# The second attention of a four-layer image network: its projections moved into the attention's own block

## Chip, cores and metric

The kernel runs on the 8 cores of one Trainium2 chip. Each core runs the same program on its own data, without talking to the others. The metric is the device time of the slowest core in microseconds (us); lower is better.

## What is computed

The input x is (2, 64, 64, 256) in float32. Four layers follow one another: a triangle attention with a feed-forward part, a self-attention over all 4096 pixels, a second self-attention with a channel attention beside it, and a deformable 3x3 convolution. The change touches the third layer, which is, cut to what matters:

```python
q = x @ Wq + bq; k = x @ Wk + bk; v = x @ Wv + bv            # 16, 16, 256 channels, 4096 pixels
pos_out = softmax(q @ k.T / 4) @ v
cq = x @ Wcq + bcq; ck = x @ Wck + bck; cv = x @ Wcv + bcv   # 16 channels each
chan_out = (softmax(ck.T @ cq / 4) applied to cv) @ Wp + bp
x = x + pos_out + chan_out
```

Every core needs K and V of all 4096 pixels of its image, but only the outputs of its own window: 22 rows of 64 pixels, that is 1408 pixels, 11 subtiles of 128.

## The kernel before

Each stage is a block: five instruction streams (SP, TensorE as PE, ScalarE as ACT, VectorE as DVE, GpSimd as POOL), written out by hand and in order, that wait for each other by semaphores. Between two blocks all engines meet. The stages are the triangle part (two blocks), `attention1` (the second layer), `project2` (the projections of the third layer), the `window` attention (the third layer), and the sampling with the convolution. A branch behind it ("rest") is only taken when the convolution reaches outside the window.

Precision is kept by splitting. A matmul in fp32 goes through the array as two instructions in the trace, each slow; fp32r goes as one. So an operand is split into `hi` (rounded to fp32r) and `lo` (the remainder), and a product is three fp32r matmuls: hi*hi, hi*lo, lo*hi. For the scores, K and Q have only 32 rows each, so the parts are stacked: K holds (hi, lo, hi), Q holds (hi, hi, lo), 96 rows, plus two rows for the negative maximum of each query. One matmul with 96 or 98 rows gives the score at full precision.

`project2` goes over 32 tiles of 128 pixels (lines 1403 to 1502). PE turns a tile (L1440, two transposes), multiplies it in fp32 with the 96 columns of `w_t` for q, k and cv (L1451) and with six fp32r matmuls of 288 columns for V, cq and ck (L1460). ACT copies the turned tile (L1471), rounds it (L1474) and adds the bias to q, k, cv (L1483); DVE makes the remainder (L1490) and adds the bias to V (L1501) and to cq, ck (L1502). SP stores q, k, cv in `qkc` and V in `v`, both in DRAM (L1428, L1430).

`attention` (from L864) then reads all of that back. Before the loop, "units" run: 32 matmuls of queries against keys, 512 columns each (L1020), whose maxima DVE reduces (L1175), and two "turn" units that put the negative maxima into Q (L1027, L1188). K, Q and V are split from their loaded copies by ACT, DVE and POOL (L1124, L1235, L1101, L1165, L1107, L1288). The channel attention runs between: 32 small matmuls (L1043), a softmax, a matmul that forms the mix (L1051), and four "channel" units (L1033) whose results DVE adds to x (L1197). Then comes the loop over 3 query tiles of 4, 4 and 3 subtiles, with 32 steps of 128 keys in each: scores (L1038), two exponentials on ACT (L1154, L1155), the remainder on DVE (L1265), and for each subtile three fp32r matmuls of 256 or 258 columns against V (L1085, L1087, L1089). The units of the next tile, its channel units among them, are spread over the steps of the running one.

## Time and profile before

| | us |
|---|---|
| median of 3 runs | 1807.51 (1806.35 to 1894.72) |
| time of the profiled execution | 1806.99 |
| its span on the slowest core (core 1) | 1805.1 |
| spans of the eight cores | 1777.4 to 1805.1 |
| PE busy | 1593.9, 88% |
| DVE, ACT, POOL busy | 1226.6, 932.7, 726.1 |

The span goes from the first to the last instruction of the slowest core; about 2 us lie around it. In the views, "L1020" is a line of the kernel before, PEld is the load of weights, an "x4" behind a row is a count of instructions, and the granted clock is TensorE's: 1.00 is 2.4 GHz, 0.50 is 1.2 GHz.

### The profile page before, as it was taken

The numbers are of one execution on the slowest core, as the hardware profiler recorded it, in microseconds if no ns is written. First come the engines' busy times: TensorE is split into PE (matmuls) and PEld (weight loads), VectorE is DVE, ScalarE is ACT, GpSimd is POOL, SyncE is SP. The second block draws the span as 40 slices with busy tenths as digits, with TensorE's granted clock in tenths as the row PEclk, the third lists the DMA queues.
The fourth block names the chain that finished last, engine by engine and source line by source line (L and its number), as shares of the span: only waits on it lengthen the run. The fifth ranks groups of instructions, "written<-read, shape, count | busy, mean of one in ns | idle before, by whom it ended". The sixth has DMA issues, their size and how long they took to land. (4 is left out here: it accounts for less than half of the span.)

```text
span 1805.1 us, 42909 instructions; the slowest of 8 cores (1777.4 to 1805.1 us)
## 1 busy us (share of the span) xinstructions
PE 1593.9 (88%) x17493; PEld 1398.1 (77%) x17493; DVE 1226.6 (68%) x1831; ACT 932.7 (52%) x2161; POOL 726.1 (40%) x324
## 2 busy tenths in 40 slices
PE   6996799999999999858999999999986899965674
PEld 5883588888888888737999999999975699943453
DVE  2337788888888888456687778767444777426564
ACT  3665255555555555445655655665655555623342
POOL 1002898898888888333310110111001600015552
PEclk9998799999999999968999999999988699976888
DMA  3236311111111110036300000000047202247773
GB/s 77 66 68 209 79 35 34 48 48 33 43 45 43 39 48 24 24 106 217 101 1 26 26 14 13 26 26 1 13 124 184 69 1 70 59 131 239 259 255 116
DMA packets 104592, 137.05 MB, mean 76 GB/s; under 512 B 19475, under 2 KB 85093, under 8 KB 104389
## 3 DMA queue, kind: packets, MB, share of 16 engines
q1 hardware_dynamic: 91413, 86.90, 17.3%
q0 software_dynamic: 12976, 47.32, 8.0%
q8 instruction: 142, 2.33, 0.5%
q14 instruction: 61, 0.50, 0.1%
HBM read 86.99 MB, written 47.19 MB: 74 GB/s over the span
## 5 line engine op out<-in xcount | busy, mean ns | idle before, releaser
L831 POOL TENSOR_TENSOR W_pool<-V,v 128x2048 f32<-128x2048 f32 x96 | 492.2, 5218 | 86.7 <-PE psum L564 58.1
L807 DVE TENSOR_TENSOR W<-V,psum 128x2048 f32<-128x2048 f32 x160 | 401.6, 2563 | 6.5 <-ACT v L687 6.5
L1085 PE MATMUL psum<-attention_V_hi,attention_e_hi 128*128 128x258 f32 x1024 | 294.0, 287 | 5.0 <-DVE attention_y L1222 4.0
L1089 PE MATMUL psum<-attention_V_hi,attention_e_lo 128*128 128x258 f32 x1024 | 289.9, 283 | 0.0
L1087 PE MATMUL psum<-attention_V_lo,attention_e_hi 128*128 128x256 f32 x1024 | 288.3, 282 | 0.0
L1265 DVE TENSOR_TENSOR attention_e_lo<-attention_e,attention_e_hi 128x512 fp32r<-128x512 f32 x256 | 185.5, 728 | 111.3 <-ACT attention_e_hi L1155 110.8
L1154 ACT ACTIVATE attention_e<-psum 128x512 f32<-128x512 f32 x256 | 153.0, 598 | 185.7 <-PE psum L1038 185.4
L1085 PEld LDWEIGHTS psum<-attention_V_hi,attention_e_hi 128*128 128x128 f32 x1024 | 194.4, 190 | 17.2 <-issue 6.0
L1087 PEld LDWEIGHTS psum<-attention_V_lo,attention_e_hi 128*128 128x128 f32 x1024 | 195.0, 190 | 9.8
L1089 PEld LDWEIGHTS psum<-attention_V_hi,attention_e_lo 128*128 128x128 f32 x1024 | 194.3, 190 | 0.0
L564 PE MATMUL psum<-W,att 128*32 128x256 f32 x2560 | 180.1, 402 | 4.9 <-DVE W L807 4.8
L1175 DVE TENSOR_REDUCE attention_tops<-psum 128x1 f32<-128x512 f32 x256 | 163.8, 686 | 26.6 <-PE psum L1020 26.3
L1311 POOL TENSOR_TENSOR attention_x_in<-attention_x_in,attention_gain_row 128x256 f32<-128x256 f32 x32 | 33.8, 1056 | 364.9 <-DVE attention_e_lo L1265 364.9
L1155 ACT ACTIVATE attention_e_hi<-psum 128x512 fp32r<-128x512 f32 x256 | 151.9, 593 | 0.0
L564 PEld LDWEIGHTS psum<-W,att 128*32 128x32 f32 x2560 | 129.0, 183 | 22.7 <-issue 14.4
L752 ACT ACTIVATE o<-psum,inverse_sums 128x256 f32<-128x256 f32 x256 | 118.1, 535 | 7.1 <-PE psum L564 7.0
L1911 DVE SCALAR_TENSOR_TENSOR dcn_blend<-dcn_pix,weight,dcn_blend 128x256 f32<-128x256 f32 x216 | 97.8, 510 | 33.3 <-issue 14.4
L1968 PE MATMUL psum<-dcn_w,dcn_bT 128*128 128x256 f32 x288 | 95.4, 463 | 26.7 <-issue 17.7
L564 PE MATMUL psum<-W_pool,att 128*32 128x256 f32 x1536 | 109.3, 391 | 4.9 <-POOL W_pool L831 4.9
L673 ACT ACTIVATE OT<-psum 128x64 f32<-128x64 f32 x128 | 28.7, 224 | 162.8 <-PE psum L577 161.4
L1038 PE MATMUL psum<-attention_Q,attention_K 98*128 98x512 f32 x256 | 102.7, 402 | 4.4 <-ACT attention_e_hi L1155 3.8
L1085 PE MATMUL psum<-window_V_hi,window_e_hi 128*128 128x258 f32 x352 | 101.0, 287 | 1.7 <-DVE window_e_lo L1265 1.3
(244 smaller groups left out, 3264.3 us busy)
## 6 DMA issues: line engine op xcount, KB each, us to landing
corners_dram<-attention_zeros SPq DMA_DIRECT2D x20, 512.0 KB
e_dram<-S SPq DMA_DIRECT2D x16, 512.0 KB, 5.8
att<-e_dram SPq DMA_DIRECT2D x64, 128.0 KB, 2.8
x_in<-in_x_dram SPq DMA_DIRECT2D x32, 128.0 KB, 2.1
x_in<-in_x_dram SPq DMA_DIRECT2D x64, 64.0 KB, 2.7
x_row<-in_x_dram SPq DMA_DIRECT2D x32, 128.0 KB, 2.1
x_dram<-xn SPq DMA_DIRECT2D x32, 128.0 KB, 2.0
h_dram<-h_out SPq DMA_DIRECT2D x32, 128.0 KB
```

What stands on the lines that cost most here:

```text
L564: m_ = nc.tensor.matmul(psum[32 * q:32 * q + QUAD * HEADS, SUMS[c % 2], g * C:(g + 1) * C], heads[:, :, c * LC + l], slot[:, l, :], start= ...
L752: m_ = nc.scalar.activation(o[:, n % 2, g * C:(g + 1) * C], psum[:, SUMS[n % 2], g * C:(g + 1) * C], ACT.Copy, scale=inverse[:, s, c, g:g ...
L807: nc.vector.tensor_tensor(W[:, w % WS], V2[:, c * LC:(c + 1) * LC, :], psum[:, V1[s % 2], None, a * C:(a + 1) * C].broadcast_to([P, LC, C] ...
L831: nc.gpsimd.tensor_tensor(W_pool[:, w % WP], V2[:, c * LC:(c + 1) * LC, :], v1[:, s % 2, a, None, :].broadcast_to([P, LC, C]), ALU.mult).t ...
L1038: nc.tensor.matmul(psum[:, 4 + k % 2, at], K[:, k * P:(k + 1) * P], Q[:, t % 2, at], start=True, stop=True).then_inc(scored, 1)
L1085: nc.tensor.matmul(psum[:, j, 0:C + 2], e_hi[:, k % RING, part], V_hi[:, k, :], start=first, stop=False)
L1087: nc.tensor.matmul(psum[:, j, 0:C], e_hi[:, k % RING, part], V_lo[:, k, :], start=False, stop=False)
L1089: m = nc.tensor.matmul(psum[:, j, 0:C + 2], e_lo[:, k % RING, part], V_hi[:, k, :], start=False, stop=final)
L1154: nc.scalar.activation(e[:, k % RING, at], psum[:, 4 + k % 2, at], ACT.Exp, scale=scale)
L1155: nc.scalar.activation(e_hi[:, k % RING, at], psum[:, 4 + k % 2, at], ACT.Exp, scale=scale).then_inc(raised, 1)
L1175: nc.vector.tensor_reduce(tops[:, j, c:c + 1], psum[:, bank, :], AX.X, ALU.max).then_inc(unit_free, 1)
L1265: nc.vector.tensor_tensor(e_lo[:, k % RING, at], e[:, k % RING, at], e_hi[:, k % RING, at].bitcast(F32), ALU.subtract).then_inc(split, 1)
```

## The change

`project2` and the window attention become one block, `window_attention`. K, Q and V of the third layer no longer go through DRAM:

- Pixels are taken in 16 pairs of tiles, 256 pixels each. The first three pairs are loaded by SP at the end of `attention1` (`prefetch`), so before the new block begins.
- `w_k` has the weights of k three times and those of cv (112 columns), `w_q` those of q three times. One fp32 product of 256 columns gives the three stacked copies of K in one PSUM bank; a second one gives Q, and runs only for the first 6 of the 16 pairs, which hold the window. ACT writes all three copies rounded, with the bias; DVE writes over the copy that has to be the remainder, straight from PSUM. Q has room for all three query tiles.
- ACT writes `V_hi` and DVE `V_lo` straight from PSUM. The bias of V is added to the mix row instead. The remainder of the turned pixels (`xT_lo`) moves from DVE to POOL.
- From the third pair on, two max units of the first query tile follow each pair; 28 of 32 lie there. The small channel matmuls lie there too, two per pair.
- The channel units of a query tile move into that tile's own loop, steps 23 to 26, as fp32 matmuls with 33 rows (`cvT`, `mix`) in place of split fp32r ones; the unit that forms the mix runs at step 2 of the first tile.
- `project2` and `attention` remain for the branch that is not taken. `attention1` writes into the `y` that the third layer uses.

```diff
+                    if prefetch and t == LAST:
+                        for u in range(2):
+                            sp.wait_ge(stored[u], 16 * len(range(u, LAST - 1, 2)))
+                        prefetch(sp)
...
+    def load_pairs(self, sp):
+        for p in range(PREFETCH):
+            sp.dma_start(self.x_in[:, p], self.x2_dram[p * PW:(p + 1) * PW, :].rearrange("(j p) c -> p j c", p=P)).then_inc(self.pairs_loaded, 16)
...
+    SPAN_AT, SPAN = 7, 16
+    CHANNEL_AT, TURN_AT, MIX_AT = 23, MT - 4, 2
...
+        K = sb("K", [3 * D + 2, HW], F32R)
+        Q = sb("Q", [3 * D + 2, COUNT * QT], F32R)
+        V_hi, V_lo = sb("V_hi", [P, MT, C + 2], F32R), sb("V_lo", [P, MT, C], F32R)
...
+                for p in range(PROJ_PAIRS - XS):
+                    sp.wait_ge(transposed, p + 1)
+                    load_pair(p + XS)
+                load(0)
...
+                def projections(p):
+                    pe.wait_ge(xT_copied, p + 1)
+                    wait(pe, k_ready, p)
+                    wait(pe, cv_copied, min(p, WINDOW_PAIRS))
+                    wait(pe, q_ready, min(p, WINDOW_PAIRS))
+                    for k in range(KC):
+                        m = nc.tensor.matmul(psum[0:3 * D + CR, 2, 0:PW], w_k[:, k, :], xT[:, p % 2, k, :],
+                                             start=(k == 0), stop=(k == KC - 1))
+                    if p < WINDOW_PAIRS:
+                        for k in range(KC):
+                            m = nc.tensor.matmul(psum[0:3 * D, 2, PW:2 * PW], w_q[:, k, :], xT[:, p % 2, k, :],
+                                                 start=(k == 0), stop=(k == KC - 1))
+                    m.then_inc(projected, 1)
...
+                def mix_scores(p):
+                    for s in (2 * p, 2 * p + 1):
+                        pe.wait_ge(v_read, 2 * (s + 1))
+                        m = nc.tensor.matmul(psum[0:CR, 3, 0:CR], cqk[:, s, CR:2 * CR], cqk[:, s, 0:CR],
+                                             start=(s == 0), stop=(s == TILES - 1))
...
+                transposes(0)
+                for p in range(PROJ_PAIRS):
+                    if p + 1 < PROJ_PAIRS:
+                        transposes(p + 1)
+                    projections(p)
+                    if p == 0:
+                        pe.wait_ge(w_split, 1)
+                    values(2 * p)
+                    values(2 * p + 1)
+                    if p > 0:
+                        mix_scores(p - 1)
+                    if p >= 2:
+                        c, half = divmod(p - 2, 2)
+                        if half == 0:
+                            pe.wait_ge(k_ready, 2 * c + 2)
+                            pe.wait_ge(q_ready, 2)
+                        for n in range(c * SUB + 2 * half, c * SUB + 2 * half + 2):
+                            unit(("max", 0, n))
+                mix_scores(PROJ_PAIRS - 1)
+                pe.wait_ge(k_ready, PROJ_PAIRS)
+                for n in range(FIRST_UNITS - SUB, FIRST_UNITS):
+                    unit(("max", 0, n))
+                for h in range(2):
+                    unit(("turn", 0, h))
...
+                def turned(p):
+                    act.wait_ge(transposed, p + 1)
+                    wait(act, projected, p - 1)
+                    wait(act, xT_split, p - 1)
+                    nc.scalar.activation(xT[:, p % 2].rearrange("p k n -> p (k n)"), psum[:, p % 2, :], ACT.Copy).then_inc(xT_copied, 1)
+                    act.wait_ge(xT_copied, p + 1)
+                    wait(act, v_done, 2 * (p - 1))
+                    nc.scalar.activation(xT_hi[:, p % 2], xT[:, p % 2], ACT.Copy).then_inc(xT_raised, 1)
+                def high(p):
+                    cols = slice(p * PW, (p + 1) * PW)
+                    act.wait_ge(projected, p + 1)
+                    nc.scalar.activation(K[0:3 * D, cols], psum[0:3 * D, 2, 0:PW], ACT.Identity, bias=b_k[0:3 * D, :]).then_inc(k_hi, 1)
+                    if p < WINDOW_PAIRS:
+                        nc.scalar.activation(Q[0:3 * D, cols], psum[0:3 * D, 2, PW:2 * PW], ACT.Identity, bias=b_q[:]).then_inc(q_hi, 1)
+                        nc.scalar.activation(cvT[0:CR, cols], psum[3 * D:3 * D + CR, 2, 0:PW], ACT.Identity,
+                                             bias=b_k[3 * D:3 * D + CR, :]).then_inc(cv_copied, 1)
+                def v_high(s):
+                    act.wait_ge(v_done, s + 1)
+                    nc.scalar.activation(V_hi[:, s, 0:C], psum[:, 4 + s % 2, 0:C], ACT.Copy).then_inc(v_hi, 1)
...
+                turned(0)
+                nc.scalar.activation(w_hi[:], w_m[:], ACT.Copy).then_inc(w_raised, 1)
+                for p in range(PROJ_PAIRS):
+                    if p + 1 < PROJ_PAIRS:
+                        turned(p + 1)
+                    if p == 0:
+                        act.wait_ge(cv_cleared, 2)
+                    high(p)
+                    v_high(2 * p)
+                    v_high(2 * p + 1)
...
+                def low(p):
+                    cols = slice(p * PW, (p + 1) * PW)
+                    dve.wait_ge(k_hi, p + 1)
+                    if p < WINDOW_PAIRS:
+                        dve.wait_ge(q_hi, p + 1)
+                        dve.wait_ge(cv_copied, p + 1)
+                    nc.vector.scalar_tensor_tensor(out=K[D:2 * D, cols], in0=psum[D:2 * D, 2, 0:PW], scalar=b_k[D:2 * D, :],
+                                                   in1=K[D:2 * D, cols].bitcast(F32), op0=ALU.add, op1=ALU.subtract).then_inc(k_ready, 1)
+                    if p < WINDOW_PAIRS:
+                        nc.vector.scalar_tensor_tensor(out=Q[2 * D:3 * D, cols], in0=psum[2 * D:3 * D, 2, PW:2 * PW],
+                                                       scalar=b_q[2 * D:3 * D, :], in1=Q[2 * D:3 * D, cols].bitcast(F32),
+                                                       op0=ALU.add, op1=ALU.subtract).then_inc(q_ready, 1)
+                def v_low(s):
+                    dve.wait_ge(v_hi, s + 1)
+                    nc.vector.tensor_tensor(V_lo[:, s, :], psum[:, 4 + s % 2, 0:C], V_hi[:, s, 0:C].bitcast(F32),
+                                            ALU.subtract).then_inc(v_read, 1)
...
+                for p in range(PROJ_PAIRS):
+                    low(p)
+                    v_low(2 * p)
+                    v_low(2 * p + 1)
+                    if p >= 2:
+                        c, half = divmod(p - 2, 2)
+                        for n in range(c * SUB + 2 * half, c * SUB + 2 * half + 2):
+                            unit(("max", 0, n))
+                dve.wait_ge(mix_scored, 1)
+                nc.vector.tensor_reduce(mix_top[:], psum[0:CR, 3, 0:CR], AX.X, ALU.max).then_inc(mix_steps, 1)
+                dve.wait_ge(mix_steps, 2)
+                nc.vector.tensor_scalar(mix_low[:], mix_top[:], -scale, None, ALU.mult).then_inc(mix_steps, 1)
+                for n in range(FIRST_UNITS - SUB, FIRST_UNITS):
+                    unit(("max", 0, n))
+                for h in range(2):
+                    unit(("turn", 0, h))
...
+                def x_low(p):
+                    pool.wait_ge(xT_raised, p + 1)
+                    wait(pool, v_done, 2 * (p - 1))
+                    nc.gpsimd.tensor_tensor(xT_lo[:, p % 2], xT[:, p % 2], xT_hi[:, p % 2].bitcast(F32),
+                                            ALU.subtract).then_inc(xT_split, 1)
...
+        projection = wq2, bq, wk2, bk, wv, bv, wcq, bcq, wck, bck, wcv, bcv, wp, bp
+        with ExitStack() as kept:
+            constants = WindowConstants(nc, kept, x2, *projection)
+            with nc.cleanup_on_exit():
+                fg_rows = fg.rearrange("d y x -> d (y x)")
+                attention(nc, chip, "attention1", range(NT), fg_rows[0:D], fg_rows[D:2 * D], pixels(h), pixels(x1), 1.0, gamma,
+                          None, None, store_x2, clear_rest, constants, y=y, affine=(g_out, be_out), prefetch=constants.load_pairs)
+            with nc.cleanup_on_exit():
+                window_attention(nc, chip, constants, x2, y, store, offset_constants)
```

ACT before, from the next to last step of `project2` (one step has the first three rows; p_ names are project2's) to the start of the window part:

```order
L1471 ACTIVATE p_xT<-psum 128x256
L1474 ACTIVATE p_xT_hi<-p_xT 128x256
L1483 ACTIVATE p_t_out<-psum,p_b_t 96x128
L1471 ACTIVATE p_xT<-psum 128x256
L1474 ACTIVATE p_xT_hi<-p_xT 128x256
L1483 ACTIVATE p_t_out<-psum,p_b_t 96x128 x2
L1414 UNCONDITIONAL_BRANCH
L1095 UNCONDITIONAL_BRANCH
L1120 ACTIVATE window_e<-ones 128x1
L1124 ACTIVATE window_K<-window_k_raw 32x1024 x2
L1101 ACTIVATE window_Q<-window_q_raw 32x512 x2
L1124 ACTIVATE window_K<-window_k_raw 32x1024 x6
```

ACT now, one of the first six pairs (256 pixels) and the start of the next:

```order
L1875 ACTIVATE window_xT<-psum 128x512
L1878 ACTIVATE window_xT_hi<-window_xT 128x512
L1884 ACTIVATE window_K<-psum,w_b_k 96x256
L1886 ACTIVATE window_Q<-psum,w_b_q 96x256
L1887 ACTIVATE window_cvT<-psum,w_b_k 16x256
L1892 ACTIVATE window_V_hi<-psum 128x256 x2
L1875 ACTIVATE window_xT<-psum 128x512
```

One copy and one rounding now serve 256 pixels, the three results of the projection are read straight into K, Q and cvT, and V_hi follows in the same pair; nothing is loaded back.

PE before, from the end of `project2` to the first scores of the loop (L1038):

```order
L1460 MATMUL psum<-p_w_hi,p_xT_lo 128x288
L1414 UNCONDITIONAL_BRANCH
L1012 UNCONDITIONAL_BRANCH
L1043 MATMUL psum<-channel_qk 16x16 x32
L1020 MATMUL psum<-window_K,window_Q 128x512 x12
L1051 MATMUL psum<-channel_wp,channel_attn 16x256
L1020 MATMUL psum<-window_K,window_Q 128x512 x20
L1033 MATMUL psum<-window_MIX,window_CV 128x256 x4
L1027 MATMUL psum<-ident,window_minus 2x128 x4
L1038 MATMUL psum<-window_Q,window_K 128x512 x3
```

PE now, from the last values of the last pair to the same scores (L1803):

```order
L1762 MATMUL psum<-window_w_lo,window_xT_hi 128x288
L1762 MATMUL psum<-window_w_hi,window_xT_lo 128x288
L1770 MATMUL psum<-window_cqk 16x16 x2
L1783 MATMUL psum<-window_K,window_Q 128x512 x2
L1770 MATMUL psum<-window_cqk 16x16 x2
L1783 MATMUL psum<-window_K,window_Q 128x512 x4
L1789 MATMUL psum<-ident,window_minus 2x128 x4
L1803 MATMUL psum<-window_Q,window_K 128x512 x3
```

The 32 max units in a row have become 4, the channel units and the mix have left this place, and no block boundary stands between.

## Rows read from the trace of the kernel before

**Rows 1.** Stretches: us, PE, PEld, DVE, ACT, POOL busy (x), granted clock, DMA share, GB/s
```profile
1318.50:1423.20 104.70, 73.25 (x492) 59.99 (x491) 61.59 (x159) 55.02 (x129) 22.57 (x19) 0.76 0.58 160
...
1423.20:1592.10 168.90, 166.26 (x1223) 157.82 (x1223) 107.65 (x186) 102.47 (x203) 12.68 (x13) 0.98 0.14 37
```

**Rows 2.** Timeline, end of attention1 to project2: start us, us, engine line op
```profile
1318.32 0.28 PE L1089 MATMUL psum<-attention_V_hi,attention_e_lo 128*128 128x258 f32 x1
...
1320.92 0.36 SPq L1992 DMA_DIRECT2D x_dram<-attention_y  x1
...
1324.99 3.08 SPq L1418 DMA_DIRECT2D p_x_in<-x_dram  x5
```

**Rows 3.** Timeline, a step of project2 and the start of the next
```profile
1341.12 0.38 PE L1440 MATMUL psum<-ident,p_x_in 128*128 128x128 f32 x2
...
1341.34 0.60 PE L1451 MATMUL psum<-p_xT,p_w_t 128*96 128x128 f32 x4
...
1341.70 0.38 PE L1460 MATMUL psum<-p_w_hi,p_xT_hi 128*128 128x288 f32 x1
...
1342.44 0.29 PE L1460 MATMUL psum<-p_w_hi,p_xT_lo 128*128 128x288 f32 x1
...
1342.58 0.38 PE L1440 MATMUL psum<-ident,p_x_in 128*128 128x128 f32 x2
```

**Rows 4.** Stretches of 4 us, columns as in Rows 1 (clock before DMA share)
```profile
1324.00:1328.00 4.00, 0.97 (x4) 0.58 (x4) 0.76 (x1) 0.93 (x2) 0.00 (x0) 0.50 0.45 129
...
1332.00:1336.00 4.00, 4.00 (x36) 4.00 (x35) 2.62 (x9) 2.85 (x9) 0.00 (x0) 1.00 0.66 185
...
1380.00:1384.00 4.00, 1.18 (x45) 1.21 (x46) 0.15 (x3) 0.20 (x1) 1.22 (x1) 0.80 0.30 97
...
1404.00:1408.00 4.00, 4.00 (x10) 2.19 (x9) 4.00 (x8) 0.65 (x3) 3.68 (x5) 0.50 0.17 25
...
1428.00:1432.00 4.00, 4.00 (x26) 3.87 (x25) 1.81 (x2) 2.14 (x5) 3.81 (x5) 0.73 0.01 2
```

**Rows 5.** Timeline, start of the window part to its first scores
```profile
1382.78 0.32 SPq L980 DMA_DIRECT2D window_k_raw<-qkc_dram  x1
...
1393.27 1.19 PE L1020 MATMUL psum<-window_K,window_Q 96*128 96x512 f32 x2 [8.59 <-DVE window_Q L1165]
...
1407.81 11.42 DVE L1175 TENSOR_REDUCE window_tops<-psum 128x1 f32<-128x512 f32 x19
...
1419.27 0.19 DVE L1178 TENSOR_REDUCE window_top<-window_tops 128x4 f32<-128x32 f32 x1
...
1422.34 0.75 DVE L1188 CAST window_Q<-psum 2x256 fp32r<-2x256 f32 x2
...
1423.20 1.22 PE L1038 MATMUL psum<-window_Q,window_K 98*128 98x512 f32 x2 [1.06 <-DVEq L1192]
```

**Rows 6.** Groups by line: count, busy us, mean ns, idle before
```profile
L1154 ACT ACTIVATE attention_e<-psum 128x512 f32<-128x512 f32 x256 | 153.0, 598 | 185.7 <-PE psum L1038 185.4
...
L1107 ACT ACTIVATE window_V_hi<-window_v_raw 128x512 fp32r<-128x512 f32 x13 | 7.2, 620 | 6.6 <-DMA window_v_raw<-v_dram 6.6
...
L1114 ACT ACTIVATE attention_y<-psum,attention_inv_g 128x256 f32<-128x256 f32 x2 | 0.9, 474 | 3.8 <-DVEq L1220 3.8
...
L1222 DVE SCALAR_TENSOR_TENSOR attention_y<-psum,attention_inv_g,attention_x_in 128x256 f32<-128x256 f32 x2 | 1.0, 484 | 0.3 <-issue 0.2
...
L1501 DVE TENSOR_TENSOR p_v_out<-psum,p_b_m 128x256 f32<-128x256 f32 x32 | 13.6, 425 | 2.0 <-PE psum L1460 2.0
...
L1502 DVE TENSOR_TENSOR channel_qk<-psum,p_b_m 128x32 f32<-128x32 f32 x32 | 5.8, 181 | 0.0
...
L1288 POOL TENSOR_TENSOR window_V_lo<-window_v_raw,window_V_hi 128x512 fp32r<-128x512 f32 x12 | 14.7, 1254 | 6.8 <-ACT window_V_hi L1107 6.6 <-issue 0.2
```

**Rows 7.** Timeline of PE, fp32 matmuls of 256 columns and what follows
```profile
613.12 1.89 PE L606 MATMUL psum<-w_sb,uT 128*128 128x256 f32 x8
...
614.85 0.61 PE L608 MATMUL psum<-ident,hT 128*128 128x128 f32 x4
```

362 lines of the change are left out of this document (345 added, 17 removed).

## Prediction

> **What bounds the kernel now.** I read the stretches first [rows 1]. From 1318.5 to 1423.2 us, between the last matmul of attention1 and the first scores of the window attention, PE is recorded busy for 73 of 104.7 us at a mean granted clock of 0.76. In the window loop behind it, up to its last matmul, PE is busy 166.3 of 168.9 us at 0.98: the loop is bound by PE, the stretch ahead of it is not. So the change can win in the stretch, and whatever it adds to PE in the loop is paid.
>
> The timeline then divides the stretch. The last matmul starts at 1318.32, the last store of x2 is issued at 1320.92, and project2's first load at 1324.99 [rows 2]. A step of project2 runs from 1341.12 to 1342.58: 1.46 us, PE without a gap [rows 3]. There are 32 such steps. The window part begins at 1382.78 with the load of K; its first max unit is at 1393.27, ten us later; 19 maxima take 11.42 us one after the other on DVE, the top is reduced at 1419.27, the casts into Q run from 1422.34, and the first scores start at 1423.20 [rows 5]. So 40.4 us go by between the start of the window part and its first scores, bound by loads at first and by DVE later. The clock, read in stretches of 4 us [rows 4]: 0.50 after the pause ahead of project2, 1.00 from 1332 on, 0.80 at 1380 to 1384 when PE ran dry, 0.50 during the maxima, and back up (0.73) at 1428 to 1432, in the loop.
>
> **The change part by part.** The new block starts where project2 started, at 1325.0: the store of x2 and the meeting of the engines stay [rows 2]. I lay out the way from there to the first scores, 98.2 us before (1423.2 - 1325.0).
>
> PE in one pair of 256 pixels: four transposes at 0.11 (two from 1341.12 to 1341.34), 0.44; V as twice six fp32r matmuls, 0.88 each (1341.70 to 1342.58), 1.76 [rows 3]. The K product is two fp32 matmuls of 256 columns, four instructions in the trace; eight such take 1.73 us (613.12 to 614.85), so 0.86 [rows 7]. Q costs the same in the first six pairs. The two small channel matmuls are not priced by these rows: between 0 and four times 0.11 (instructions of 128 columns), and I take 0.1 since they have 16 columns. Two max units of 512 columns cost 0.5, by the columns of a V matmul (0.147 for 288). Sum 3.66; but two whole steps of project2, which do nearly the same up to the K product, take 2.92 where these parts say 3.06. I take 3.55, and 4.4 with Q.
>
> ACT in a pair: copy of 512 columns from PSUM 0.60, rounding 0.62, K 0.47 (nearest row: 128x256 from PSUM with a scale per row), Q and cvT 0.47 each in the first six, V_hi at most 2 x 0.47 [rows 6]. Together 2.6, and 3.6 in the first six. DVE: K's remainder 0.48 (the same form of instruction on 128 rows), Q's the same, V_lo and cq/ck 2 x (0.42 + 0.18) [rows 6], two maxima 2 x 0.60 (11.42 / 19) [rows 5]: 2.9 and 3.4. POOL: one remainder of 1.25 [rows 6]. All are below PE, if the hand-overs fit. They are new, since one PSUM bank holds the projections: PE may write it again only when DVE has read it. In the first six pairs that chain is 1.72 (K and Q) + 0.2 + 3 x 0.47 + 2 x 0.48 + 0.1 = 4.4, as long as PE's own work: no slack. Later ACT first ends copy and rounding, at about 1.45 after the product began; K until 1.9, its remainder until 2.4, and PE comes back at 3.55: 1.1 to spare. POOL's remainder starts at 1.45, ends at 2.7, and is wanted a pair later: hidden. The loads of 256 KB each are three pairs ahead: hidden.
>
> The sum to the first scores:
> - Start. The clock is low, as it was there before [rows 4]. Eight transposes at half speed, 2.1; K and Q product at half speed, 3.4; then ACT 3 x 0.47 behind a wait, DVE 2 x 0.48, 0.5 of hand-overs. Second product at 1325.0 + 8.4.
> - Pair 1 by the chain, 4.4. Pairs 2 to 5, 4.45 each, 17.8. Pairs 6 to 14, 9 x 3.55 = 32.0.
> - Pair 15 to its last maximum on DVE, 5.1: ACT and DVE follow PE with V_lo at about 3.8, then two maxima. The channel softmax's two steps on DVE, 0.5. Four maxima that can't start earlier, 2.6. The top, its negative, turns, casts and first scores, 3.0: before they took 3.9, from 1419.27 to 1423.20, with DVE's four additions for the channel units among them [rows 5]. Together 11.2.
>
> That is 8.4 + 4.4 + 17.8 + 32.0 + 11.2 = 73.8 us in place of 98.2: 24.4 less. What is gone is the block boundary (4 us), the loads of K and Q (10 us), and 28 of 32 maxima that stood by themselves; what comes back is their time on PE and the longer pairs.
>
> The loop gets dearer. Eleven channel matmuls in fp32, 0.43 each [rows 7], and the mix, 0.2, stand in it; before there were seven in fp32r at 0.12, and the first four lay ahead of the loop beside DVE's work. 4.7 + 0.2 - 0.8 = 4.1 on a full PE. The work on Q that ACT and DVE lose in the loop is worth nothing, they were not late. Bounds: 0 if PE has gaps where the units fall, 5 at most.
>
> The low clock at the start of the loop I leave as it was: PE is nearly idle in the last 8 us ahead of it, as it was at 1380 when the clock fell [rows 4]. Prefetch and the longer list of weights run inside attention1 under a full PE; SP waits there for nobody new: 0, at most 1.
>
> 24.4 - 4.1 = 20.3. The profiled execution took 1806.99 with a span of 1805.1; 1.9 lie around it. 1805.1 - 20.3 + 1.9 = 1786.7 us. The median shown, 1807.5, is 0.5 above the profiled execution, which I neglect.
>
> **The rivals.**
>
> The hand-overs set the pair, not PE. For it: PE, ACT, DVE and POOL now meet in every pair, one bank for K, Q and cv has no second copy, and the chain has no slack in the first six pairs. Against it: in project2 each hand-over was hidden, and later pairs have 1.1 us spare. Price up to 0.6 per pair, 9.6: 1796.
>
> The end is cheaper. If PE's clock stays up over the last 8 us, the loop starts warm. Before, it began at half speed and rose only between 1428 and 1432, at about 1430 by the mean of 0.73 [rows 4]: 7 us at half speed, 3.5 lost; with a start that is 1 us shorter, 1782. For it: PE is at full work until the last pair, and has matmuls in between. Against it: the clock fell when PE ran dry at the end of project2 [rows 4], and the last 8 us ahead of the loop hold only some 2 us of matmuls.
>
> The clock stays low through the projections: the slower side. PE waits in each of the first six pairs for DVE and ACT; if these pauses keep the clock at 1.2 GHz, PE's work doubles. During the maxima before, the clock stood at 0.50 although PE was recorded busy 4.0 of 4.0 us, with DVE setting the pace [rows 4]. Price: 9 x 3.55 + 4 x 4.4 = 49.6 once more, and some 5 in the first two pairs and the end: 1841. It turns the sign from 20.3 us on, that is when 6 of the 14 pairs run at half speed. Against it: in project2 the clock was 1.00 with PE full, and by the sum PE is at least 95% full here. The Trainium skill, page "TensorE: Matmul & The Clock Gate", section "A second HAM failure mode: psum-queue depth-cycling", says that a PE that idles briefly between groups of matmuls while it cycles through PSUM banks can fall back to the low clock again and again. By that rule this block would be such a case and the time that of this rival; by the rows of project2, with the same kind of banks and a full PE, it is not.
>
> The change does more than its sum: the units beside the pairs cost PE nothing, and the loop takes the channel matmuls in gaps. Then 8 to 9 us less than forecast, 1778. Against it: PE is full in both places [rows 1, 3]. A gain of over 2% would need 36 us, and the whole stretch is 98.
>
> **How the numbers follow.** Forecast 0.60; hand-overs 0.20; cheaper end 0.10; more than the sum 0.05; low clock 0.05. Predicted time: 1786.7. Range: downward the cheaper end and a start 2 us shorter with pairs at 3.45, 1777; upward the hand-overs at full price and 3 us for what separates two executions, 1800. Two per cent is 36 us, and about what a measurement of this kernel tells from no change. Faster by more needs nearly twice the sum: 0.04. Slower by more needs the low clock at full price or beyond (1843.7): 0.02. Within 2%: 0.94, on the fast side of it.
>
> **What would show it.** Right: K products (the fp32 rows of 112 x 256) start every 4.4 us for pairs 1 to 5 and every 3.55 later; PE without gaps over 0.3 us from pair 6 on, granted clock 1.00; first scores 74 us after the block's start; the loop 4 us longer than the 168.9 it took before (1423.2 to 1592.1) [rows 1]. Wrong: a regular gap ahead of the K product, put down to DVE (hand-overs); a clock below 1.00 between the third and the last pair (low clock); a stretch of over 11 us between the last V matmul and the first scores; a start later than 5 us after the last store of x2, if the prefetch or the weights end last there.

## The result and the profile after

The changed kernel takes 1793.38 us (median of 20 runs, 1785.43 to 1991.01) where the kernel before takes 1813.92 in the same comparison (20 runs, 1801.58 to 1978.55). Some executions of either kernel run with a lower granted clock on the cores of one die and take longer; the medians hold them, and the ratios and their intervals leave them out. The ratio is 0.9885, 95% interval 0.9859 to 0.9912: 20.9 us faster (16.0 to 25.6), clear of no change and less than 2%. The profiled execution took 1787.12 us.

First the page of the changed kernel: span, then busy time of each engine.

```profile
span 1785.0 us, 42589 instructions; the slowest of 8 cores (1763.0 to 1785.0 us)
...
PE 1590.5 (89%) x17464; PEld 1394.9 (78%) x17464; DVE 1220.8 (68%) x1817; ACT 919.0 (51%) x2122; POOL 717.4 (40%) x313
```

The cores' spans lie 22 us apart, more than the effect. So I read every kernel's profile on all eight cores, by the same three instants: the last V product of the first attention, the first scores of the window attention, its last V product. This table has the means over the cores, in us, good to 0.1.

```
kernel                  at the first  to first  window  behind   span
                        instant       scores    loop    it
before                  1317.3        103.4     168.9   202.1    1791.6
after                   1316.2         81.6     175.8   201.5    1775.1
e1_channel_split        1317.2         81.3     167.8   206.3    1772.6
e2_channel_in_twos      1316.7         81.6     173.7   203.3    1775.2
e3_maxima_behind        1316.7         98.3     176.2   203.9    1795.2
e4_pe_kept_busy         1316.0         81.5     173.9   203.7    1775.0
e5_no_prefetch          1316.1         83.8     176.1   200.1    1776.1
e6_k_copied_twice       1316.0         84.3     176.0   207.0    1783.3
e7_weights_first        1315.6         80.9     176.1   205.4    1778.0
e8_together             1317.8         81.3     167.4   202.1    1768.7
e9_split_and_weights    1316.5         81.1     168.2   202.6    1768.4
e10_split_timed         1316.2         81.3     167.9   201.1    1766.5
```

In the changed kernel the stretch to the first scores is 81.5 to 81.8 us on the eight cores and the loop 175.3 to 176.4; the part behind the loop, the same code in all, varies from 194 to 214 us. What the change touches is read from the middle columns: 21.8 us less ahead of the first scores, 6.9 more in the loop, 14.9 net. One thing in the kernel before blurs the second figure: on two of its cores the clock stays at 0.50 for the first eight us of the loop, which takes them 169.9 and 171.9 us; on the other six it takes 168.0 to 168.6, and against these the loop is 7.6 us longer.

The stretches of the changed kernel, core 3, columns as in [rows 1]:

```profile
1313.50:1394.84 81.34, 69.83 (x446) 58.02 (x445) 55.10 (x141) 44.67 (x97) 24.70 (x19) 0.94 0.24 66
1394.84:1570.80 175.96, 174.60 (x1239) 160.47 (x1240) 107.52 (x189) 98.98 (x196) 0.00 (x0) 0.98 0.12 33
```

Against [rows 1], PE is now busy for 69.8 of 81.3 us at a clock of 0.94 (73 of 104.7 at 0.76 before): there is less of both, the idle time and the slow time. In the loop PE has 1.4 us idle, and the stretch is longer because PE has more to do.

The timeline of the start, core 3, which answers to [rows 2] and the head of [rows 5]:

```profile
1320.02 1.94 PE L1737 MATMUL psum<-ident,w_x_pairs 128*128 128x128 f32 x8 [6.41 <-PEq L2553]
...
1321.80 2.05 PE L1747 MATMUL psum<-window_xT,w_w_k 128*112 128x256 f32 x4
...
1324.20 1.26 POOL L2054 TENSOR_TENSOR window_xT_lo<-window_xT,window_xT_hi 128x512 fp32r<-128x512 f32 x1 [0.45 <-ACT window_xT_hi L1878]
...
1324.33 1.75 DVE L2014 TENSOR_TENSOR window_w_lo<-w_w_m,window_w_hi 128x576 fp32r<-128x576 f32 x1
...
1326.13 0.40 PE L1762 MATMUL psum<-window_w_hi,window_xT_hi 128*128 128x288 f32 x1 [1.38 <-DVE window_w_lo L2014]
...
1328.27 1.03 PE L1747 MATMUL psum<-window_xT,w_w_k 128*112 128x256 f32 x4
```

The block starts at 1320.02, 6.7 us behind the last V product as before, and PE transposes at once. The first V product waits 1.38 us for `w_lo`, whose subtraction took 1.75 us while GpSimd worked too. The second K product starts at 1328.27.

A pair behind the first six, from its K product to the next one:

```profile
1355.04 1.03 PE L1747 MATMUL psum<-window_xT,w_w_k 128*112 128x256 f32 x4
...
1355.72 0.48 PE L1762 MATMUL psum<-window_w_hi,window_xT_hi 128*128 128x288 f32 x1
...
1357.58 0.27 PE L1770 MATMUL psum<-window_cqk 128*16 128x16 f32 x4
...
1357.77 0.73 PE L1783 MATMUL psum<-window_K,window_Q 96*128 96x512 f32 x2
...
1358.34 0.60 PE L1737 MATMUL psum<-ident,w_x_pairs 128*128 128x128 f32 x4
...
1358.78 1.03 PE L1747 MATMUL psum<-window_xT,w_w_k 128*112 128x256 f32 x4
```

By the distances of the starts: K product 0.68, V 1.86, small channel matmuls 0.19, two max units 0.57, transposes 0.44, together 3.74. PE has no gap. From the second K product to the last one only one gap is left, ahead of the third K product, 0.26 to 0.27 us on every core; the waited-for instruction stands first:

```profile
1332.17 0.48 DVE L1940 SCALAR_TENSOR_TENSOR window_Q<-psum,w_b_q,window_Q 32x256 fp32r<-32x256 f32 x1
...
1332.80 1.09 PE L1747 MATMUL psum<-window_xT,w_w_k 128*112 128x256 f32 x4 [0.27 <-DVE window_Q L1940]
```

Pairs 2 to 5 (counted from 0, starts 1332.80 to 1351.31) take 4.66, 4.62, 4.61 and 4.62 us without a gap. That is PE's own work: the 3.74 of a later pair and 0.86 for the Q product.

Stretches of 4 us through the block, as in [rows 4]:

```profile
1320.00:1324.00 4.00, 3.98 (x14) 3.22 (x15) 3.23 (x3) 2.79 (x5) 1.34 (x2) 0.52 0.37 116
...
1336.00:1340.00 4.00, 4.00 (x28) 3.31 (x27) 3.10 (x8) 2.61 (x7) 1.00 (x1) 1.00 0.24 65
...
1356.00:1360.00 4.00, 4.00 (x30) 3.53 (x29) 2.80 (x8) 2.62 (x6) 1.28 (x1) 1.00 0.29 70
...
1388.00:1392.00 4.00, 2.37 (x9) 0.94 (x8) 3.96 (x10) 0.36 (x2) 0.44 (x1) 1.00 0.64 86
1392.00:1396.00 4.00, 2.17 (x6) 0.87 (x6) 1.98 (x9) 0.36 (x1) 0.00 (x0) 0.51 0.32 107
1396.00:1400.00 4.00, 3.16 (x13) 2.79 (x13) 2.08 (x3) 2.75 (x6) 0.00 (x0) 0.50 0.00 0
```

The granted clock is 1.00 from 1324 to 1392, and 0.50 again when the first scores start, as it was before.

The end of the block, where [rows 5] had nineteen maxima in a row, now has four:

```profile
1389.53 2.55 DVE L1959 TENSOR_REDUCE window_tops<-psum 128x1 f32<-128x512 f32 x4
...
1394.84 1.19 PE L1803 MATMUL psum<-window_Q,window_K 98*128 98x512 f32 x2 [0.77 <-DVEq L1975]
```

Last, a step of the loop with a channel product, on PE:

```profile
1451.00 0.40 PE L1803 MATMUL psum<-window_Q,window_K 98*128 98x512 f32 x1
1451.33 0.70 PE L1798 MATMUL psum<-w_mix,window_cvT 33*128 33x256 f32 x2
1451.96 0.39 PE L1858 MATMUL psum<-window_V_hi,window_e_hi 128*128 128x258 f32 x1
1452.18 0.28 PE L1860 MATMUL psum<-window_V_lo,window_e_hi 128*128 128x256 f32 x1
```

and on the weight load, same stretch:

```profile
1451.33 0.29 PEld L1798 LDWEIGHTS psum<-w_mix,window_cvT 33*128 33x128 f32 x2 [0.26 <-issue]
1451.96 0.19 PEld L1858 LDWEIGHTS psum<-window_V_hi,window_e_hi 128*128 128x128 f32 x1 [0.33 <-issue]
1452.07 0.19 PEld L1860 LDWEIGHTS psum<-window_V_lo,window_e_hi 128*128 128x128 f32 x1
```

Other weights are loaded about 0.12 us ahead of their product (1452.07 for 1452.18). Those of the fp32 product on 33 rows, and of the fp32r product behind it, begin with the product itself, after 0.26 and 0.33 us in which the load had nothing to wait for. A step with such a product takes 2.50 us from scores to scores; a bare one 1.66 to 1.69.

A "turn" unit of the next tile stands in the same place in its step, two transposes and so four fp32 instructions, but on 128 rows:

```profile
1457.67 0.40 PE L1803 MATMUL psum<-window_Q,window_K 98*128 98x512 f32 x1
1457.90 0.60 PE L1789 MATMUL psum<-ident,window_minus 128*2 128x128 f32 x4
1458.26 0.36 PE L1858 MATMUL psum<-window_V_hi,window_e_hi 128*128 128x258 f32 x1
1458.46 0.28 PE L1860 MATMUL psum<-window_V_lo,window_e_hi 128*128 128x256 f32 x1
...
1457.69 0.52 PEld L1789 LDWEIGHTS psum<-ident,window_minus 128*2 128x2 f32 x4
```

Its step takes 2.12 us, 0.46 more than a bare one, where four instructions of 128 columns take 0.44 by themselves. Its weights are loaded 0.21 us ahead. So going from fp32r to fp32 and back costs PE next to nothing here.

### The profile page after: what moved, and what is told of

It reads as the page before. It is cut to its first block and busy times, and to the rows that moved or that the text cites. A ratio compares the mean times of both kernels' runs of the same rounds, so it can differ in the third digit from the quotient of the medians.

```text
span 1785.0 us, 42589 instructions; the slowest of 8 cores (1763.0 to 1785.0 us)
## 1 busy us (share of the span) xinstructions
PE 1590.5 (89%) x17464; PEld 1394.9 (78%) x17464; DVE 1220.8 (68%) x1817; ACT 919.0 (51%) x2122; POOL 717.4 (40%) x313
## 5 line engine op out<-in xcount | busy, mean ns | idle before, releaser
L2497 PE MATMUL psum<-dcn_w,dcn_bT 128*128 128x256 f32 x288 | 90.6, 445 | 32.0 <-ACT dcn_bT L2473 22.3
```

The lines of the kernel that those rows point to most:

```text
L2497: m = nc.tensor.matmul(psum[:, 4 + s % 2, 0:C], bT[:, n % 2, k, :], w[:, t, k, :], start=(t == 0 and k == 0), stop=(t == TAPS - 1 and k == ...
```

## The experiments

Ten kernels, each a variation of the changed kernel.

**The channel products.** Theory: going to fp32 and back costs about 0.4 us per visit besides the products' own time. Two kernels vary the products. The first gives the channel product operands split into high and low parts for fp32r, 96 rows and 256 columns, made by GpSimd during the projections:

```diff
-                        m = nc.tensor.matmul(psum[:, bank, 0:C], cvT[:, q0:q0 + P], mix[:], start=True, stop=True)
+                        m = nc.tensor.matmul(psum[:, bank, 0:C], CVP[:, q0:q0 + P], MIX[:], start=True, stop=True)
```

> The loop of the third layer (first scores to last matmul against V) took 168.9 us before and 175.8 us in the changed kernel, each a mean over the cores. Theory: the eleven channel matmuls in fp32 are the cause; a step that holds one takes 2.50 us where a bare step takes 1.66, so 0.84 and not the 0.43 that its columns need. With the split fp32r form put back (three parts of 32 rows each, made by GpSimd during the projections) such a step should take 1.79 as before, and the loop 168 us. Rival: the loop is longer because the units moved into the tile's own loop and the mix with them, whatever their form: 175 to 176. Second rival: GpSimd's new work on SBUF holds back VectorE: projections 1 to 2 us longer than 81.6 from the last matmul of attention1 to the first scores; by the first theory they stay at 81.6.

Measured: the loop takes 167.8 us, 8.0 less. The row in place of the fp32 one, and what stands around it (core 3):

```profile
1449.06 0.40 PE L1806 MATMUL psum<-window_Q,window_K 98*128 98x512 f32 x1
1449.30 0.28 PE L1801 MATMUL psum<-window_MIX,window_CVP 96*128 96x256 f32 x1
1449.41 0.29 PE L1861 MATMUL psum<-window_V_hi,window_e_hi 128*128 128x258 f32 x1
```

The product costs 0.11 us here; the scores ahead of it give 0.24 in place of 0.33, the V product behind it 0.13 in place of 0.22. The step takes 1.78 to 1.81 us, and 11 x (0.84 - 0.12) = 7.9 us is the whole of the difference. The stretch ahead of the loop stays at 81.3, so GpSimd's new work holds nothing back. But the edit changes two things at once, the type and the number of rows, 33 to 96; the turn unit above, fp32 on 128 rows at no extra price, speaks for the rows and against the type.

The second leaves the products as they are, but puts two into one step, so that there are half as many visits and the same number of products:

```diff
-            if CHANNEL_AT <= k < CHANNEL_AT + subs[t]:
-                found += [("channel", t, k - CHANNEL_AT)]
+            if CHANNEL_AT <= k < CHANNEL_AT + 4 and (k - CHANNEL_AT) % 2 == 0:
+                found += [("channel", t, n) for n in range(k - CHANNEL_AT, min(k - CHANNEL_AT + 2, subs[t]))]
```

> Channel matmuls stay fp32, but stand two in one step (steps 23 and 25) in place of one in each of four. Theory: 0.4 us of the 0.84 is paid once for going from fp32r to fp32 and back, the rest per matmul. A step with two then takes 1.66 + 2 x 0.43 + 0.4 = 2.9 us and its neighbour 1.66; the loop loses 5 x 0.4 = 2 us: 173.8. Rival: each fp32 matmul with 33 rows costs 0.84 by itself: a step with two takes 3.3 and the loop stays at 175.8.

Measured: 173.7 us.

```profile
1447.04 0.39 PE L1803 MATMUL psum<-window_Q,window_K 98*128 98x512 f32 x1
1447.36 1.13 PE L1798 MATMUL psum<-w_mix,window_cvT 33*128 33x256 f32 x4
1448.42 0.39 PE L1858 MATMUL psum<-window_V_hi,window_e_hi 128*128 128x258 f32 x1
```

The step takes 2.91 us (the next scores start at 1449.95), 1.22 above the bare step behind it, where one product cost 2.50 - 1.66 = 0.84. The second product in a visit so adds 0.4, the 0.43 of [rows 7], and the visit itself costs 0.4. That confirms a price per visit, and not what it is paid for. In the loop: 11 x 0.43 + 11 visits x 0.4 = 9.1 us with single visits.

**The maxima.** Do the max units cost PE time inside the pairs, and what is it worth that they lie there? All 32 behind the projections:

```diff
-                    if p >= 2:
-                        c, half = divmod(p - 2, 2)
...
-                            unit(("max", 0, n))
...
-                for n in range(FIRST_UNITS - SUB, FIRST_UNITS):
+                for n in range(FIRST_UNITS):
```

> All 32 maxima of the first query tile stand behind the last pair again, nothing else is changed. Theory: TensorE sets the pair, so pairs from the third on lose the 0.5 us of two max units (3.74 to 3.24, 14 pairs, 7 us), and 28 maxima at 0.61 to 0.65 come behind, 17 to 18 us: from the last matmul of attention1 to the first scores 81.6 + 10 to 11 = 92 us, with TensorE's clock at 0.50 for most of the maxima. Rival: the hand-overs set the pair, and the maxima were free there: pairs stay at 3.74 and the stretch becomes 99 us.

Measured: later pairs 3.23 us, 0.51 less. Pairs 2 to 5 stay at 4.58, and now PE has a gap of 0.26 to 0.28 us ahead of each K product from the third to the seventh: with less for PE to do, the hand-over is what is left. The stretch is 98.3 us, 16.7 longer. The maxima, towards their end (core 1), and the stretch of 4 us in their middle:

```profile
1403.43 4.72 PE L1783 MATMUL psum<-window_K,window_Q 96*128 96x512 f32 x6
1403.45 5.42 DVE L1953 TENSOR_REDUCE window_tops<-psum 128x1 f32<-128x512 f32 x7
```

```profile
1392.00:1396.00 4.00, 3.95 (x6) 1.44 (x5) 3.53 (x6) 0.00 (x0) 0.00 (x0) 0.50 0.00 0
```

They run from 1383.92 to 1408.87, 0.78 us each, the clock at 0.50: 25 us. So PE does set the later pairs, as the theory had it, and the length that stood with the rival came from dearer maxima. Dearer than before, too: there the maxima went through six PSUM banks, DVE reduced one after the other without a gap, and each took 0.60 [rows 5]. Here they go through two banks, PE and DVE take turns, and DVE has 0.08 to 0.12 us between two of them. So the 16.7 us are more than what the place beside the projections wins against the kernel before. With 32 x 0.18 = 5.8 us taken off for the banks, about 11 of the 21.8 us are left, an estimate from these rows that no run separates.

**The clock at the loop's start.** Products that nothing reads keep PE at work between the last projections and the first scores:

```diff
+                def idle(count):
+                    for _ in range(count):
+                        nc.tensor.matmul(psum[:, 2, :], Q[0:3 * D, 0:P], K[0:3 * D, 0:BANK], start=True, stop=True)
...
+                    idle(3 if n == FIRST_UNITS - SUB else 2)
                     unit(("max", 0, n))
+                idle(5)
```

> Adds 17 matmuls of 512 columns whose results nobody reads, in the gaps between the last pair and the first scores, so that TensorE does not run dry there. Theory: the clock then stays at 1.00 into the loop, whose first seven us ran at 0.50: the loop becomes 3 to 3.5 us shorter, 172.5, and the stretch ahead of it stays at 81.6 or loses up to 0.8 by faster turns. Rival: the clock falls all the same or the added matmuls delay the last maxima: the loop stays at 175.8 and the stretch grows by 1 to 2 us.

Measured: the loop takes 173.9 us, 1.9 less where the theory had 3 to 3.5, at the same stretch ahead of it (81.5). On six cores the clock stays at 1.00 and the loop takes 173.6, 2.3 less; on cores 0 and 5 it falls in the loop, which takes 174.7 and 175.1. Core 1 across its first scores (1393), and core 5 across its own (1398):

```profile
1393.00:1397.00 4.00, 2.72 (x16) 2.04 (x17) 2.00 (x5) 3.05 (x6) 0.00 (x0) 1.00 0.00 0
1397.00:1401.00 4.00, 4.00 (x30) 3.28 (x29) 2.15 (x4) 2.17 (x4) 0.00 (x0) 1.00 0.02 4
```

```profile
1398.00:1402.00 4.00, 2.62 (x13) 1.50 (x13) 2.09 (x6) 2.85 (x6) 0.00 (x0) 1.00 0.00 0
1402.00:1406.00 4.00, 4.00 (x20) 3.71 (x19) 1.39 (x2) 1.28 (x3) 0.00 (x0) 0.57 0.02 4
```

Core 1 kept its clock. Core 5 lost it over 3 us into the loop, when PE was already full. What PE had done before is the gaps between the first scores, where no filling stood (2.62 us busy of 4); no run fills these, so that they are the reason is not shown. The low clock at the loop's start is worth 2.3 us on a core that keeps its clock.

**The early loads.** The three loads are moved from the end of the first attention into the new block:

```diff
-        sp.wait_ge(self.pairs_loaded, 16 * PREFETCH)
...
+                for p in range(XS):
+                    load_pair(p)
```

> The first three pairs of rows are loaded when the block begins and no longer at the end of the first attention; nothing is left out. If the early loads carry part of the shorter start, the first transposes come about 3 us later (a load of a pair takes 2.6 to 3.0 us from its issue to its landing in the trace of before), the start grows from 8.3 to about 11.3 us and the mean stretch from the first attention's last product to the first scores from 81.6 to about 84.5 us; the loop stays at 175.8. The rival: the loads land while the weights are split, so that the start stays within 0.7 us of 8.3 and the stretch within 0.7 us of 81.6.

Measured: 83.8 us, 2.2 more. On core 3 the first transposes come 9.4 us behind the last V product in place of 6.7, as the theory had it, and the first pair is then 1.0 us shorter (7.25 to the second K product in place of 8.25), so that the start grows less than expected. The loads were not hidden; the early ones carry 2.2 us of the gain.

**The hand-overs.** ScalarE copies K twice:

```diff
+                    nc.scalar.activation(K[0:3 * D, cols], psum[0:3 * D, 2, 0:PW], ACT.Identity, bias=b_k[0:3 * D, :])
+                    act.drain()
                     nc.scalar.activation(K[0:3 * D, cols], psum[0:3 * D, 2, 0:PW], ACT.Identity, bias=b_k[0:3 * D, :]).then_inc(k_hi, 1)
```

> ScalarE copies each K product of the projections out of PSUM twice, to the same place: about 0.47 us more of ScalarE in each of 15 pairs; nothing is left out. If TensorE sets the pairs from the seventh on, these stay at 3.73 to 3.75 us, and only the first six, in which the hand-over showed as a gap of 0.27 us of TensorE, may grow, by 0 to 0.47 us each: a stretch of 81.6 to 84.4 us. The rival, that the hand-overs between the engines set every pair: each grows by about 0.47 us, the later ones to 4.2 us, and the stretch by 7 us to 88.6.

Measured: 84.3 us, 2.7 more. Pairs 6 to 14 stay at 3.75 to 3.80, the last at 3.31; pairs 1 to 5, 4.53 to 4.66 us before, take 5.08 to 5.13. Here is ACT's second copy in such a pair (core 3), with DVE behind it and PE's product at the end:

```profile
1339.11 0.47 ACT L1886 ACTIVATE window_K<-psum,w_b_k 96x256 fp32r<-96x256 f32 x1
...
1341.08 0.48 DVE L1942 SCALAR_TENSOR_TENSOR window_Q<-psum,w_b_q,window_Q 32x256 fp32r<-32x256 f32 x1
...
1341.71 1.09 PE L1747 MATMUL psum<-window_xT,w_w_k 128*112 128x256 f32 x4 [0.30 <-DVE window_Q L1942]
```

PE sets the later pairs, where the second copy vanishes in the slack. In pairs 2 to 5 two bounds lie almost on each other. PE's own work takes 4.60 us and leaves no gap in the changed kernel, so my expectation was wrong to speak of a gap in each of the first six; the hand-over PE to ACT to DVE to PE takes 4.58 by e3_maxima_behind. With the second copy, which puts 0.54 us between the starts of the two, the hand-over is the longer one and 0.51 us of it show.

**The start.** The two parts of the weights are made ahead of everything else on ACT and DVE:

```diff
-                turned(0)
                 nc.scalar.activation(w_hi[:], w_m[:], ACT.Copy).then_inc(w_raised, 1)
+                turned(0)
...
+                dve.wait_ge(w_raised, 1)
+                nc.vector.tensor_tensor(w_lo[:], w_m[:], w_hi[:].bitcast(F32), ALU.subtract).then_inc(w_split, 1)
                 nc.vector.memset(cvT[0:D, :], 0.0).then_inc(cv_cleared, 1)
```

> ScalarE makes the high part of the weights ahead of its first copy of a transpose and VectorE makes their low part ahead of the clears of cvT; nothing is left out. In the profile after, the low part took 1.75 us on VectorE while GpSimd ran a subtraction of its own (0.76 us in the profile before), and the first V product waited 1.38 us for it. Theory: alone on its way the operation takes about 0.76 us again, the wait is gone, and the start falls from 8.3 to about 7.1 us, the mean stretch from 81.6 to about 80.4. The rival: the first V product is then held by the low part of the rows or by the copies of the transposes, which come later by as much as the weights came earlier, and the start stays within 0.4 us of 8.3.

Measured: `w_lo` takes 0.76 us again, and PE no longer waits for it:

```profile
L2008 DVE TENSOR_TENSOR window_w_lo<-w_w_m,window_w_hi x1: 759/759/759, 1320.0 to 1320.0; 128x576 fp32r<-128x576 f32 x1
```

The first V product starts 4.1 us behind the block's first transposes (1323.44 - 1319.32) where it was 6.1, but the second K product only 0.85 us earlier than in the changed kernel (7.40 behind them, 8.25 there). ACT's copy of K is late now, for the clears of cvT that stand behind `w_lo` on VectorE:

```profile
1324.12 0.47 ACT L1884 ACTIVATE window_K<-psum,w_b_k 96x256 fp32r<-96x256 f32 x1 [1.26 <-DVE window_cvT L2010]
```

The stretch is 80.9 us, 0.7 less and not 1.2. It lies between the theory and the rival, and the loop is 0.3 longer: together 257.0, where the changed kernel has 257.4.

**The three together,** with a ratio of its own:

> Three edits at once: the channel products of the window attention from operands split into high and low parts in fp32r (as in e1_channel_split), the weights' parts made first (e7_weights_first), and TensorE kept at work between the last projections and the first scores by products that nothing reads (e4_pe_kept_busy). Nothing is left out. Theory: the three act in different places and add up. The loop falls from 175.8 by 8.0 (fp32 products gone) and by 1.9 (the clock at its start) to about 166; the stretch ahead of it falls by the 1.2 us of the weights to about 80.4; the whole by some 11 us against the changed kernel, that is a ratio to the kernel before of about 0.982 where the changed kernel had 0.9885. The rival: they overlap, since a loop that starts without the low clock has the operand splitting on GpSimd in its way; then the ratio is above 0.985.

Measured: 1781.56 us median (6 runs), ratio 0.9852, interval 0.9799 to 0.9906, which holds the theory's 0.982 and the rival's 0.985 both. Stretch 81.3, loop 167.4. The split is there whole; the clock's 1.9 us shrank to 0.4 against e1_channel_split, since on the three cores that I read (1, 3, 5) the clock fell in the loop's first 4 us (0.87, 0.89, 0.69) and was still low in the next (0.70, 0.68, 0.50). The sum of theory, 166, was missed by 1.4 us, which is the rival's side though not for its reason. The start was no shorter than in e1_channel_split. I then suspected GpSimd's first subtraction, which was long (core 3; shortest, median and longest of 16 in ns):

```profile
L2063 POOL TENSOR_TENSOR window_xT_lo<-window_xT,window_xT_hi x16: 1263/1286/1986, 1325.1 to 1385.4; 128x512 fp32r<-128x512 f32 x16
```

**The start once more, with the split.** DVE's addition to the mix row is moved out of GpSimd's first subtraction, and the filling is left out:

```diff
-                nc.vector.memset(cvT[:], 1.0).then_inc(cv_cleared, 1)
                 nc.vector.tensor_tensor(mix[:], mix[:], constants.bv[:], ALU.add).then_inc(mix_steps, 1)
+                nc.vector.memset(cvT[:], 1.0).then_inc(cv_cleared, 1)
```

> The channel products split for fp32r, and the weights' parts made first, as in e8_together, but without the products that keep TensorE busy, and with VectorE's addition to the mix operand ahead of the clear of cvT instead of behind it. Nothing is left out. In e8_together that addition (two inputs in SBUF, 0.35 us) fell into GpSimd's first subtraction, which took 1.99 us there and 1.26 to 1.29 in the others of its kind, and the first V product waited for it. Theory: a VectorE operation with two SBUF inputs and a GpSimd operation stand in each other's way; with the addition out of it the first subtraction takes about 1.27 us again and the mean stretch is 80.7 us (81.3 in e8_together). The rival: the subtraction is longer for another reason (the first of the block beside cold TensorE or the loads), stays at 1.99 us, and the stretch at 81.3. The loop is at 167.8 as in e1_channel_split, since fp32 products are gone. The ratio to the kernel before: 0.983 to 0.984.

Measured: 1780.44 us median (6 runs), ratio 0.9845, interval 0.9796 to 0.9894; stretch 81.1, loop 168.2. The long subtraction is gone:

```profile
L2056 POOL TENSOR_TENSOR window_xT_lo<-window_xT,window_xT_hi x16: 1264/1286/1292, 1319.9 to 1379.3; 128x512 fp32r<-128x512 f32 x16
```

So the two operations do stand in each other's way, but that was not what held the start. The cores fall into two groups: a stretch of 80.5 to 80.7 with a loop of 168.5 to 168.6 on five, 81.8 to 81.9 with 167.4 to 167.6 on three. The sum is 249.1 to 249.5 on all. What differs is PE's own speed in the first pair. The Q product of core 3, with a clock of 0.76 around it (1319 to 1323):

```profile
1320.99 1.03 PE L1753 MATMUL psum<-window_xT,w_w_q 128*96 128x256 f32 x4
```

and of core 0, with 0.50 (1326 to 1330):

```profile
1327.97 1.91 PE L1753 MATMUL psum<-window_xT,w_w_q 128*96 128x256 f32 x4
```

In the loop it is the other way round: in its second 4 us core 0 has 0.73 and core 3 has 0.50. In this execution, what the start wins by an earlier clock the loop loses by a later one. That is no rule: in e1_channel_split the same sum lies between 248.2 and 250.3. The same slow Q product of 1.91 us stands in e8_together on core 3, and so my expectation, that the first V product waited for the subtraction there, was wrong.

**The split alone, timed.**

> The kernel of e1_channel_split again, now timed: the channel products of the window attention split for fp32r, nothing else changed and nothing left out. Its loop was 8.0 us shorter than the changed kernel's on the mean of the cores. Theory: those are on the path of every core and come back whole in the time: the changed kernel's ratio of 0.9885 falls by 8/1814, to about 0.984. The rival: the convolution behind the loop gives part of it back (its mean was 4.8 us longer in e1_channel_split), and the ratio stays at 0.987 or above.

Measured: 1803.19 us median (6 runs), ratio 0.9848 from three of them, interval 0.9778 to 0.9917. Stretch 81.3, loop 167.9, and 201.1 behind it, so the 206.3 of e1_channel_split was one execution's. The ratio is 0.001 from the theory's 0.984, but the interval reaches beyond the rival's 0.987, so the time of the slowest core alone doesn't decide. The mean over the cores does. In the executions behind the ratios it is 1776.4 us for the changed kernel (14), and 1767.5 for this one (3), 1768.0 for e8_together (6) and 1768.9 for e9_split_and_weights (5): 7.5 to 8.9 less. The 14 executions with the split lie between 1765.8 and 1770.0, those of the changed kernel between 1773.0 and 1780.4. The 8 us of the loop come back whole.

## Why the prediction was right, and where it wasn't

The forecast was 1786.7 us against a median of 1807.5, a ratio of 0.9885; measured 0.9885. That is more agreement than the steps deserve. On the mean of the cores the two stages give 14.9 us, not 20.3. The rest of the measured 20.9 (16.0 to 25.6) is mostly not in the mean core at all. Over the executions behind the ratios the mean core takes 1776.4 us with the change (14) and 1792.7 before (17, those that ran beside the experiments): 16.3 less, 1.4 more than the stages give. The slowest core, which the metric counts, lies 12.7 us above that mean with the change and 15.8 before, 3 us more. The forecast had no such term, so it agrees with the measured ratio by luck. Whether the change has a part in these 3 us, no run here shows.

- **Start, 8.4 us.** 8.25 on core 3. The clock was low as said, up to about 1323.8. The size is right by luck, the content was not: DVE was done with Q at 1327.31, and the second K product at 1328.27 came behind the V products, which had waited 1.38 us for `w_lo`. That wait was not foreseen.
- **Pairs 1 to 5, 4.4 and 4.45 each.** 4.53, then 4.61 to 4.66: 0.8 us more in all. Pair 1 ends in the one gap and so goes by the chain, as said; the others are PE's own work, as said, with the chain 0.03 us under it (e3, e6).
- **Pairs 6 to 14, 3.55 each, 32.0.** 3.74 to 3.75, the last 3.31: 33.3. The parts as summed, 3.66, were nearer than the value taken; the discount read from two steps of `project2` was wrong here. The small matmuls cost 0.19 in place of 0.1, V 1.86 in place of 1.76, the max units 0.57 in place of 0.5, the K product 0.68 in place of 0.86. That PE sets these pairs held: e3 took work from PE and they got shorter, e6 gave work to ACT and they didn't change.
- **Pair 15 and the end, 11.2.** 10.3.
- **The sum, 73.8.** 74.8 on core 3, so 23.4 us less than the 98.2 of core 1 before. The mean over the cores is 21.8, as core 1 was also 1.5 us slower than the mean in this stretch (104.9 to 103.4): a base read on the slowest core takes that core's own excess for the program's.
- **The loop, 4.1 dearer.** This is the step that failed: 6.9. The mechanism was right, that the channel products are paid on a full PE, and the price wasn't: 0.84 us each where I took 0.43 [rows 7]. Those rows show products on 128 rows one after the other; these stand on 33 rows between products on 98 and 128. The mix, on 16 rows, was mispriced in the same way: it lengthens its step by 0.72 us (scores at 1402.84 on core 3) where I took 0.2. With 11 x 0.84, 0.7 and 7 x 0.12 saved it would be 9.1. In return PE waits less inside the loop: 1.1 us on every core, where before it was 2.1 to 2.8 on the six cores with a short loop, and most of the difference is DVE's `window_e_lo` (0.3 now, 1.1 to 1.3 before). The sum is 7.8, against 7.6 on these six cores and 6.9 on the mean. That the waits went because the work on Q left the loop, which I had put at nothing, is argued and not shown.
- **The clock at the loop's start** was low as before, as said, and worth 1.9 us on the mean and 2.3 on a core that keeps its clock (e4), where I had put 3.5.
- **The early loads.** They were counted in the start and in no term of their own; e5 gives them 2.2 us.

The rivals. Hand-overs for every pair: they set pair 1 and are level with PE in pairs 2 to 5; the later pairs are PE's. A cheaper end: it was 0.9 us cheaper, but the clock did not stay up. More than the sum: the opposite, both places were full. The low clock through the projections did not happen: 1.00 in every stretch of 4 us from 1324 to 1392. The changed kernel tests it little, as PE stopped there only for 1.38 and for 0.27 us. The experiments test it more: PE stopped for 0.26 to 0.28 us ahead of five K products in e3 and for about 0.3 ahead of four and 0.8 ahead of one in e6, and the clock stayed at 1.00 through these pairs on all cores. By the Trainium skill, page "TensorE: Matmul & The Clock Gate", section "A second HAM failure mode: psum-queue depth-cycling", a PE that stops briefly between groups of matmuls while it cycles through PSUM banks may fall back to the low clock. The pairs do not show it; the maxima of e3, where PE takes turns with DVE over two banks at a clock of 0.50, agree with it.

## What to carry to other kernels

Price an operation from rows in which it and its neighbours have the shape that they will have: a product on 33 rows between products on 98 and 128 took twice what the same columns take on 128 rows. Then look for the same neighbourhood with one thing different before naming the cause: the turn unit had the change of type without the change of rows. Where a reduction that sets the pace can be fed from work that is being produced anyway, put it there; by the estimate above that was half of the gain ahead of the loop. When a part is put back to price it, put it back in its old form: two banks in place of six made the maxima 0.18 us dearer each. And compare stages over all cores, and look at each: one core's stretch can be off by more than the terms argued about, and two cores out of eight moved the mean of the loop by 0.7 us.

## What the runs showed of the hardware

- An fp32 product on 33 rows between fp32r products on 98 and 128 rows costs PE 0.4 us besides its own time: 0.09 ahead of it, 0.20 behind it, 0.09 on the product after that. The starts lie 0.33, 0.63 and 0.22 apart in the changed kernel; in e1_channel_split the first and the last are 0.24 and 0.13, and of the 0.63 the product itself has 0.43. Its weights and those behind it are not loaded ahead. The mix, fp32 on 16 rows, costs 0.3 besides its own 0.43 in the same place. A turn unit, fp32 on 128 rows, costs 0.02, and its weights are loaded ahead. K's product in the projections, fp32 on 128 rows and 256 columns, passes over to the fp32r V products at no price either: from its start to that of the second V product it is 1.00 us (1355.04 to 1356.04), and four times 0.216 [rows 7] and 0.13 for a V product make 0.99. So the type by itself is not what is paid for. No run has a product of few rows in fp32r at such a place, so whether it would cost the same is open.
- A subtraction or addition with two inputs in SBUF on VectorE and a subtraction on GpSimd delay each other. `w_lo` took 1.75 us when it started 0.13 us after GpSimd's (1.26 us), 1.36 us when it started 0.53 us after it (e1_channel_split), and 0.76 us alone. The other way round, an addition of 0.35 us at 1325.58 on VectorE fell into GpSimd's subtraction begun at 1325.06, which took 1.99 us; with the addition elsewhere, 1.29 at most. The Trainium skill, page "SBUF — State Buffer", section "SBUF: two separate sides", says that the two share a pair of ports which one instruction holds whole while the other is blocked. By that rule `w_lo` would start with GpSimd's end at 1325.46 and finish at 1326.2; it finished at 1326.08. The trace agrees there. It does not in the other case: GpSimd had begun first, so that the addition would have waited, and it took the 0.35 us that it takes alone (1325.17 in e1_channel_split), while GpSimd's became 0.7 longer. The measurement decides: the one that begins second can delay the first. Why by twice its own time, no run here settles.
- The moment at which the clock rises differs between the cores of one execution by enough to shift 1.2 us from one stage to the next (e9).
